# Order of issue of the four gate projections in a fused decoder block

## The diff under test

The same 64 matmuls per item are issued at other places of the list. Before, gates 0 and 1 are projected together after head 5, gate 2 after `turn_small` and gate 3 between heads 8 and 9. After, gate 0 comes before head 6, gate 1 before head 8, gate 2 before head 10, and gate 3 after `scan` 0 and head 11, before head 12. Head 6 moves ahead of `turn_small`, and head 7 ahead of `arg` 0. Nothing else differs.

```diff
      ("M", "xs", 3), ("R", "head", 4), ("M", "soft_b", 0), ("M", "conv", 2), ("R", "head", 5), ("M", "conv", 3),
-     ("M", "silu", 0), ("M", "gate_in", 0), ("M", "gate_in", 1), ("M", "gate_copy", 0), ("M", "gate_copy", 1),
-     ("M", "turn_small", 0), ("M", "gate_in", 2), ("M", "sub", 0), ("R", "head", 6), ("M", "gate_copy", 2),
-     ("M", "arg", 0), ("M", "sub", 1), ("R", "head", 7), ("M", "exp", 0), ("M", "xdt", 0), ("M", "arg", 1),
-     ("R", "head", 8), ("M", "exp", 1), ("M", "lm", 0), ("M", "sub", 2), ("M", "gate_in", 3), ("R", "head", 9),
-     ("M", "gate_copy", 3), ("M", "lm", 1), ("M", "arg", 2), ("R", "head", 10), ("M", "exp", 2), ("M", "scan", 0),
-     ("M", "turn_xs", 1), ("M", "sub", 3), ("M", "sub", 4), ("R", "head", 11), ("M", "combine", 0), ("R", "head", 12),
+     ("M", "silu", 0), ("M", "gate_in", 0), ("M", "gate_copy", 0), ("R", "head", 6),
+     ("M", "turn_small", 0), ("M", "sub", 0), ("R", "head", 7),
+     ("M", "arg", 0), ("M", "sub", 1), ("M", "gate_in", 1), ("M", "exp", 0), ("M", "xdt", 0), ("M", "arg", 1),
+     ("M", "gate_copy", 1), ("R", "head", 8), ("M", "exp", 1), ("M", "lm", 0), ("M", "sub", 2), ("R", "head", 9),
+     ("M", "lm", 1), ("M", "arg", 2), ("M", "gate_in", 2), ("R", "head", 10), ("M", "gate_copy", 2),
+     ("M", "exp", 2), ("M", "scan", 0),
+     ("M", "turn_xs", 1), ("M", "sub", 3), ("M", "sub", 4), ("R", "head", 11), ("M", "combine", 0), ("M", "gate_in", 3),
+     ("R", "head", 12), ("M", "gate_copy", 3),
      ("M", "xdt", 1), ("M", "arg", 3), ("M", "lm", 2), ("M", "y", 0), ("R", "head", 13), ("M", "exp", 3),
```

## The program it belongs to

```python
x = x + mamba2(layernorm(x))               # the "M" steps
x = x + causal_attention(layernorm(x), ctx, ctx)   # 16 heads of 32: the "R" steps
x = x + ffn(layernorm(x))                  # quantized, 512 -> 2048 -> 512: the "R" steps

def mamba2(h):
    r = h
    x = rmsnorm(h) * ln_weight
    gate, xBC, dt = split(x @ in_proj_w.T, [1024, 1024 + 1152])
    xs, B, C = split(silu(causal_conv4(xBC) + conv_b), [1024, 1088])
    dt = softplus(dt + dt_bias)
    y = chunked_scan(xs * dt, dt * A, B, C) + D * xs      # 64 heads of 16, chunks of 64
    y = rmsnorm(y * silu(gate)) * norm_weight
    return r + y @ out_proj_w.T
```

## Where the time went without the edit

| what | value |
|---|---|
| time, median of three runs | 1618.8 us |
| span of the profiled execution | 1620.1 us |
| PE busy | 1407.3 us (87%) |
| DVE, ACT, POOL busy | 877.8 (54%), 686.6 (42%), 459.6 (28%) us |
| gate, xs and B/C/dt projections, PE L523 | 312.1 us busy, 17.5 us idle before them |
| exponentials of the heads, ACT L1162 | 256 of 417 ns in the mean |
| PE's share of the chain that ended last | 62% |
| granted TensorE clock, in tenths, by 40 slices | 9885687589956898589966898579875898569557 |

### One profiled run, no edit

How to read it: one execution, slowest core, us unless ns; L and a number is a source line. 1 busy time by engine, 2 the same in 40 slices (tenths; PEclk the granted TensorE clock), 3 DMA queues, 4 the chain that set the end, 5 groups by cost and what they waited for, 6 DMA issues and landing times.

```text
span 1620.1 us, 21892 instructions
## 1 busy us (share of the span) xinstructions
PE 1407.3 (87%) x7402; PEld 984.4 (61%) x7402; DVE 877.8 (54%) x1893; ACT 686.6 (42%) x1447; POOL 459.6 (28%) x372
## 2 busy tenths in 40 slices
PE   3878799979997999979998899978999799979974
PEld 2656477745775466745776467754766457755652
DVE  4664353584546664484546654475536755475234
ACT  0581054353525354353625445343544436253334
POOL 1056102360034402360035402262025501343001
PEclk9885687589956898589966898579875898569557
DMA  6361001210102001210102001110011101110000
GB/s 211 98 191 53 0 6 36 66 33 7 42 27 66 8 7 41 65 33 8 41 26 66 8 7 41 40 53 14 20 36 52 33 8 41 26 53 7 7 0 13
DMA packets 32078, 64.55 MB, mean 40 GB/s; under 512 B 11040, under 2 KB 11040, under 8 KB 31840
## 3 DMA queue, kind: packets, MB, share of 16 engines
q1 hardware_dynamic: 30688, 58.90, 13.2%
q0 software_dynamic: 1280, 4.20, 0.7%
HBM read 58.36 MB, written 4.72 MB: 39 GB/s over the span
## 4 chain that ended last, share of the span: by engine, by line
PE 62%; POOL 11%; DVE 9%; issue 9%; ACT 6%; DMA 1%; SPq 1%; POOLq 0%; DVEq 0%; ACTq 0%
PE psM L523 17%; PE psR L651 9%; PE psM L637 7%; PE psM L561 7%; PE psO L669 5%; PE psR L653 3%; PE psR L661 3%; POOL xbd L1283 2%; POOL lring L1258 2%; POOL xdec L1276 2%; PE psR L708 2%; POOL xn_xT L1294 1%; POOL xdec L1274 1%; PE psR L723 1%; DVE lring L887 1%
## 5 line engine op out<-in xcount | busy, mean ns | idle before, releaser
L523 PE MATMUL psM<-xn_xT,winT 128*128 128x256 f32 (+1 forms) x1152 | 312.1, 432 | 17.5 <-ACT xn_xT L1080 5.9
L1258 POOL TENSOR_TENSOR lring<-lring,tokc 128x1024 f32<-128x1024 f32 x64 | 133.4, 2084 | 592.3 <-ACT tokc L1124 309.4
L523 PEld LDWEIGHTS psM<-xn_xT,winT 128*128 128x128 f32 (+1 forms) x1152 | 242.9, 217 | 68.3 <-ACT xn_xT L1080 8.6
L1022 DVE TENSOR_REDUCE mx<-psR 128x1 f32<-128x128 f32 x128 | 37.1, 290 | 393.6 <-PE psR L653 392.8
L651 PE MATMUL psR<-hb 32*128 32x128 f32 (+1 forms) x512 | 186.7, 451 | 8.4 <-ACT hb L1152 6.8
L561 PEld LDWEIGHTS psM<-xbd,lring 128*64 128x64 f32 x2048 | 164.5, 184 | 18.6 <-issue 18.6
L561 PE MATMUL psM<-xbd,lring 128*64 128x32 f32 x2048 | 168.5, 261 | 0.0
L669 PEld LDWEIGHTS psO<-cx,q 128*128 128x128 f32 x768 | 144.4, 276 | 16.0 <-DVE ot L1035 16.0
L669 PE MATMUL psO<-cx,q 128*128 128x32 f32 x768 | 141.2, 334 | 14.0 <-DVE ot L1035 14.0
L1204 ACT COPY q<-psR 128x384 f32<-128x384 f32 x128 | 61.2, 478 | 188.9 <-PE psR L661 188.9
L788 DVE TENSOR_TENSOR lring<-lring,gramd 128x1024 f32<-128x1024 f32 x64 | 120.9, 1899 | 0.3
(11 more groups left out here) (185 smaller groups left out, 2132.7 us busy)
## 6 DMA issues: line engine op xcount, KB each, us to landing
lring<-cum_rows SPq DMA_DIRECT2D x128, 256.0 KB, 4.1
lring<-in_L_attn_in_proj_w_dram SPq DMA_DIRECT2D x17, 256.0 KB, 4.7
x_in<-in_x_dram SPq DMA_DIRECT2D x8, 512.0 KB, 4.6
hb<-in_L_ffn_w_dram SPq DMA_DIRECT2D x16, 256.0 KB, 3.1
vq<-in_L_ffn_w_dram SPq DMA_DIRECT2D x16, 256.0 KB, 3.9
cx<-in_ctx_dram SPq DMA_DIRECT2D x8, 512.0 KB, 3.5
out_dram<-ot POOLq DMA_DIRECT2D x16, 256.0 KB, 2.4
b_rows<-in_L_ffn_b_dram SPq DMA_DIRECT2D x1, 1024.0 KB, 7.5
```

Source lines behind the costliest of these rows:

```text
L523: ins = pe.matmul(ps[0:n, T * j:T * j + T], winT[:, k, c0:c0 + n], xT[:, k, :], start=(k == 0), stop=(k == KH - 1))
L1258: g_.tensor_tensor(t, t, tokc[:, a, HG * g:HG * g + HG].unsqueeze(2).to_broadcast([P, HG, CH]), ALU.subtract).then_inc(diff_ready.sem, 1)
```

## Forecast, written ahead of the run

TensorE was taken to bound the pass between heads 5 and 12. Per pass, 6.2 us (wait) and 1.4 (gate) lost, about 5 gained: some 2.5 slower, by seven about 17 us, so 1635 us, range 1596 to 1664.

## Measured

The kernel now needs 2.6% more time.

The changed kernel took 1662.1 us (median; 1657.2 to 1665.8) beside 1616.9 us for the kernel before on the same chip: a ratio of 1.026, 95% interval 1.020 to 1.033, or some 45 us more. The profiled executions had spans of 1655.6 and 1620.1 us, so what follows accounts for 35.5 of the 45 us.

A forecast was written before the change was run, and what follows sets the result against it.

The forecast's parts named there:

- The wait before head 6: TensorE idle between gate 0 and head 6, whose scores need a bank drained by late ScalarE exponentials: 6.2 us per pass.
- The clock falls in the gap: In the idle time before head 6 the clock drops to 1.2 GHz; heads 6 and 7 run slow until gate 1.
- the gap of 3.9 us: Gap in the earlier profile, about 3 us into which the prediction read the clock as falling to 1.2 GHz.
- The rival: Clock stays high in the gap, a pass gains about 7 us, near 1570 us; faster by over 2% got 0.15.
- About 5 gained: Gain per pass from gates 2 and 3 further back raising the clock in head 10, scan 0, heads 12 and 13.
- The sum: Per pass: 6.2 us lost to the wait, 1.4 to one more gate, about 5 gained; some 2.5 us slower.
- one more gate that starts low: One additional gate projection per pass starts at half clock, costing 1.4 us.
- two gates at 4 us with half of it lost: Gates 2 and 3 each save some 4 us; windows of high clock lost earlier cost about half of that.

## Review

### Why the prediction was right about the direction, and short in size

**Main cause.** The change put head 6's scores on TensorE right behind gate 0, while on ScalarE head 6's exponentials, which free the PSUM bank of those scores, stayed behind the silus of the scan's inputs and the gate copy. Head 6 then could not start sooner than about 10 us after gate 0 had started, and TensorE had only gate 0 (3.7 us at 2.4 GHz, 6.2 to 6.4 where it started at 1.2 GHz) to do in that time. Before the change it had gates 0 and 1, the small transposes and gate 2 there, 14.8 us in one pass (791.7 to 806.55). With the silus and the gate copy behind head 6 on ScalarE, and TensorE's order left as in the changed kernel, the time fell from 1662.1 to 1612.4 us, below the kernel before; of the 43.0 us between the profiled spans 20.6 were waits before heads 6 to 8 and 24.4 a shorter busy time of the same matmuls, less 2.0 of other waits. Head 6's move alone, in the kernel before, cost 71 us (1693.1); gates 2 and 3 moved alone gained 0.4% (1613.8).

Point by point:

- *The wait before head 6 (forecast 6.2 us in each of seven passes).* The mechanism was right, step by step: silu 3 late behind DVE's convolution, the gate copy, the table, the exponentials, then the scores. The size was 6.41 us in the first pass and 3.25 to 3.27 in the other six, since gate 0 ran mostly at half clock there; gate and wait together took 9.5 us, forecast 10.0.
- *The clock falls in the gap and heads 6 and 7 run slow until gate 1.* So it was: the granted clock reached 1.2 GHz before the gap was over (2.4 us into it in the pass shown, 4.9 in the first pass; in the gap of 3.9 us that the forecast went by it was 2.4 too, not 3) and rose in gate 1. But the gap is not the whole reason: with the silus and the gate copy behind head 6, and no gap, the clock fell behind head 6 and head 7 ran at 1.2 GHz all the same. The rival, that the clock stays high and the kernel gets near 1570 us, did not happen. What the clock costs in the gap by itself is not settled: with 7 matmuls added to fill the gap the kernel took 1653.4 us, 9 less than the changed kernel, with intervals that overlap (1.016 to 1.026 and 1.020 to 1.033). That run shows why so little came of it. Where gate 0 ran fast, TensorE waited for 3.5 us behind the filling, because ScalarE sets when head 6 starts.
- *"About 5 gained" per pass: this is the step that failed.* The forecast took the higher clock in head 10, scan 0 and heads 12 and 13 as time. Scan 0 did run at 2.4 GHz (the 32 small matmuls of its two pieces took 3.71 us where they had taken 6.63), and TensorE's busy time fell by 25.3 us, 3.6 a pass. The sum had 3.6 too (5 gained less 1.4 for one more gate that starts low), but that is luck: all four gates now started low, so the projections took 25.9 us more (338.0 against 312.1), 3.7 a pass and not 1.4, and everything else on TensorE took 51.2 less, 7.3 a pass and not 5. (The 5 is not what its own terms give either: two gates at 4 us with half of it lost make 4.) And a shorter busy time was not a shorter pass. From scan 0 to scan 1, with gate 3 (5.2 us) now in it, a pass got only 2.1 us shorter. DVE and ScalarE, not TensorE, set the end of that stretch: from DVE's first maximum of head 14 to TensorE's transposes of head 15 it takes 8.9 us in both kernels. TensorE's row of scan 0, DVE's of head 14 and TensorE's of head 15, before,

```profile
832.74 6.63 PE L561 MATMUL psM<-xbd,lring 128*64 128x32 f32 x64
...
846.84 0.29 DVE L1022 TENSOR_REDUCE mx<-psR 128x1 f32<-128x128 f32 x1 [1.81 <-PE psR L653]
...
855.73 0.87 PE L661 MATMUL psR<-ident,vq 128*128 128x128 f32 x3 [0.38 <-ACT vq L1162]
```

  and after:

```profile
857.07 3.71 PE L563 MATMUL psM<-xbd,lring 128*64 128x32 f32 x64
...
870.95 0.29 DVE L1024 TENSOR_REDUCE mx<-psR 128x1 f32<-128x128 f32 x1 [5.85 <-PE psR L655]
...
879.85 0.88 PE L663 MATMUL psR<-ident,vq 128*128 128x128 f32 x3 [3.51 <-ACT vq L1164]
```

  In that time DVE does the maxima of two heads and seven operations of the scan, and ScalarE an exponential of the scan ahead of those of head 15. TensorE got there at a higher clock and stood still for 3.51 instead of 0.38 us: what was left of the clock's gain turned into a wait. The waits before heads 14 and 15 are 26.2 us longer in all (28.8 and 2.6), about as much as the busy time fell.
- *Left out of the sum: the wait before head 8.* Its exponentials stand behind the copy of gate 1 on ScalarE, which waits for gate 1 to end on TensorE; 1.49 us in each of seven passes, 10.4 us. The copy is not all that can hold it there: with gate 1 put back in front of head 6 (1631.6 us) head 8 waited for 1.64 to 1.68 us, behind an exponential of the scan.

The measured sum over the seven passes: 26.0 us before head 6 (43 forecast), some 11 more before heads 7 and 8 (not forecast), 26.2 more before heads 14 and 15 (not forecast), 25.3 less of busy time (25 forecast) and 2.6 less of other waits, which is the 35.5 us between the two profiled spans. The long waits before heads 14 and 15 are not by themselves the loss: with gates 2 and 3 alone moved they stood at the same 28.8 us, and that kernel was 0.4% faster than the one before. That they are why the higher clock did not pay for the wait before head 6 is read from the trace; no run took them away.

That ScalarE works its list strictly in order is what the Trainium skill states in "TensorE: Matmul & The Clock Gate", section "Architectural detail: the array is 16× 32×32, not 1× 128×128"; the trace agrees: head 6's exponentials, whose input DVE had ready at 808.0, stood behind silu 3 until 817.7, and their move ahead of it took the wait away. The Trainium skill's "Perfetto Trace Analysis", section "Optimization Strategy", says of one gap that repeats that it "can mean there isn't enough SBUF/PSUM for the next tile to be allocated". Here the gap is a wait for a bank, but with the same banks a change of order alone ended it.

### What to carry to other kernels

When a schedule is shared by several engines, moving a step on the busiest engine also moves its helpers on the others: look up, for each moved step, what stands in front of its exponential or copy on the other engine, and when that ends. Work that seems free to be spread out may be what covers another engine's late stretch; here the gates that stood together ahead of head 6 covered the 10 us that DVE and ScalarE needed. And a higher clock is worth only as much as the stretch that TensorE itself ends: where another engine's chain ends it, the gain shows up as a wait.

### What the runs showed of the hardware that was not expected

The same gate, in the same place of the pass, ran in two ways: in the run with 7 filling matmuls gate 0 took 3.70 us in five passes and 6.2 to 6.5 in the two others, because the granted clock had fallen to 1.2 GHz at the end of head 5 in those. TensorE had not been idle before it fell: in the pass of the changed kernel that is shown it was busy for the whole of 806 to 812 us, and the clock fell near 809.4, in the small matmuls of head 5 (stretch, length, busy of PE, PEld, DVE, ACT, POOL; PEclk third from the end):

```profile
806.00:808.00 2.00, 2.00 (x16) 1.44 (x15) 0.79 (x3) 1.65 (x7) 0.00 (x0) 1.00 0.00 0
808.00:810.00 2.00, 2.00 (x12) 1.48 (x11) 1.87 (x6) 1.98 (x3) 0.00 (x0) 0.84 0.00 0
810.00:812.00 2.00, 2.00 (x10) 1.82 (x9) 1.93 (x10) 1.95 (x5) 0.00 (x0) 0.50 0.21 36
```

So passes of one execution differ by several us for no difference in the program (187.2 to 194.8 us in the run with 7 filling matmuls, from one pass's first transposes to the next's), and one pass alone is a poor measure.
